# Sixteen-head attention: q held as four zero-padded copies, so the first scores run over all 128 rows of the array

## The chip, the cores and the metric

One Trainium2 chip, one of its cores. The metric is device time of one execution in microseconds (us), the median of several runs. Engines are named as in the profile: PE (TensorE matmuls), PEld (its weight loads), DVE (VectorE), ACT (ScalarE), POOL (GpSimd), SP (the queue that starts most transfers).

## What is computed

The reference is four layers on x of shape (32, 128, 128), each an attention and a feed-forward with a residual. The change touches the attention of layer 0 ("cross") and of layer 2 ("masked"). Cut to what matters, with b the 32 batch items:

```python
h = layernorm(x)                                # 32 x 128 x 128
q, k, v = h @ wq.T + bq, ctx @ wk.T + bk, ctx @ wv.T + bv
q, k, v = split into 16 heads of 8
score = einsum('bhqd,bhkd->bhqk', q, k) / sqrt(8)
out = softmax(score) @ v
x = x + out @ wo.T + bo                         # layer 0
# layer 2: no biases, no wo; where the mask is false all scores of a query are -1e9
```

## The kernel before

All matrices of one batch item are 128 by 128, so an item is one tile. The kernel runs six phases in turn: cross attention ("a0", with the routing of the first experts in its later ticks), attention with one head ("a1"), experts ("f1"), masked attention ("a2"), self attention ("b2", causal, with routing), and an eight-head attention ("a3"); expert phases stand between. The function `attention16` builds cross, masked and self attention; `causal` is true for self attention alone.

Every engine's program is written out by hand as a loop over ticks (`unrolled`), and engines meet by semaphores. In a tick several items are in flight, each at its own stage: `item(F)` is normalised, turned and projected, `item(L)` gets its first scores, `item(L + 1)` has its operands stacked, `item(L + 2)` gets its second scores and its exponentials, `item(L + 3)` its values, `item(O)` its output. So one tick advances one item through each stage, and a phase is 32 ticks and a few more to fill and drain. The order of an engine's work within a tick is the order of the calls in `tensor`, `vector`, `scalar` and `pool`.

The scores are computed twice. First, queries in the partitions of PSUM, only for the maximum of each row: `pe_scores` (L463) multiplies q turned (`qT`, head dimension in partitions) with `kx`, which holds k turned four times, each copy masked to one head of each group of four. Heads lie 8 to a group of 32 rows: 16 heads are four groups of 32 partitions with four heads each. A matmul of L463 takes the 32 rows of one group and gives the scores of its four heads (128 by 512, one bank of PSUM); `half` 0 and 1 do two groups each. `v_max` on DVE (L716) reduces a half. Second, keys in the partitions, for the exponentials: `pe_scoresT` (L478) with `kS` and `qS`, with the maximum and the low part of k and q carried in extra rows; `a_exp` on ACT (L954) reads them.

What a tick does on the engines around the change, outside self attention:

- DVE: `v_kx` (L708, makes kx from PSUM), statistics and normalisation (L288), `v_max` half 0, the values (L724, L726), `v_qkv` (L602 in cross, L605 and after in masked; reads the projections), the residual, `v_max` half 1.
- ACT: `a_qT` (L917, copies q turned from PSUM to `qT`, once `s_kx` says that kx is made), `a_qS` (L931, four copies of 32 rows each), `a_hT` (L941), in later ticks of cross a second turned tile (L2468), `a_kS` (L923), `a_exp` twice.
- PE: turns of q and k (L424), stacks (L430), values (L494) of the first pair, the turn of h (L404), L478 half 0, L463 half 0, values of the second pair, the projections (L415, L416, which wait for `a_hT`), the output (L519 or L521), L463 half 1, L478 half 1.

`qT` has a slot for each of four items (RING), `kx` for two. POOL zeroes some tiles at the start (L869 to L875); `n_pad` counts these, and PE, DVE and ACT wait for that count once, ahead of their first tick.

Of the kernel before, what the change touches and what calls it, by code (L numbers as in the profile page):

```python
# [13 lines left out]
F32 = mybir.dt.float32  # L14
F32R = mybir.dt.float32r
# [7 lines left out]
B, T, D, C = 32, 128, 128, 96  # L23
RING = 4
# [22 lines left out]
def counted_from(before):  # L47


    def at(sem, value):  # L50
        return value + before.get(sem.name, 0)
    return at


def due(value):

    return not isinstance(value, int) or value > 0
# [7 lines left out]
def unrolled(last):  # L65

    def tick(t):
        return lambda lag: Item((t - lag) // RING, (t - lag) % RING) if 0 <= t - lag < B else None
    for t in range(B + last):
        yield tick(t)  # L70


def build(nc, a, out):
    ctx = ExitStack()
    with ctx:
        def sb(name, shape, dt=F32):
            return ctx.enter_context(nc.sbuf_tensor(name, shape, dt))
# [3 lines left out]
        def sem(name):  # L81
            if name not in sems:
                sems[name] = ctx.enter_context(nc.semaphore(name))
            return sems[name]
# [15 lines left out]
        def weight(phase, name, shape, place=None):  # L100
# [108 lines left out]
        vx = sb("vx", [T, RING, 4 * 136])  # L209
        sum_cols = [vx[:, :, 128 * j:128 * j + 128].rearrange("p r (g c) -> p r g c", c=32)  # L210
                    [:, :, :, (16, 17, 0, 1)[j]:(16, 17, 0, 1)[j] + 1] for j in range(4)]
        qT = sb("qT", [D, RING, T], F32R)
        kx = sb("kx", [D, 2, 4, T], F32R)
        kS = sb("kS", [128, 2, 4, T], F32R)
        qS = sb("qS", [128, 2, 4, 4, T], F32R)
# [23 lines left out]
        S_ps, ST_ps = PS[:, 0:2, :], PS[:, 2:4, :]  # L239
        TP = [PS[:, 4, :], PS[:, 5, :]]  # L240
        FR, OB = PS[:, 6, :], PS[:, 7, :]
# [67 lines left out]
        def attention16(p, before, kind, post=None):  # L309
            at = counted_from(dict(reached))  # L310
            has_bias, masked, causal = kind == "cross", kind == "masked", kind == "self"
# [16 lines left out]
            s_qkv, s_qkf, s_v = sem("qkv"), sem("qkf"), sem("v")  # L328
            s_hi, s_lo = sem("hi"), sem("lo")
            s_pad = sem("pad")  # L330
            n_pad = 3 if kind == "cross" else 2 if masked else 0
            s_turn, s_kx, s_qT = sem("turn"), sem("kx"), sem("qT")
            s_tk, s_kS, s_tq, s_qS = (sem(n) for n in ("tk", "kS", "tq", "qS"))
            s_s, s_mx = sem("s"), sem("mx")
# [117 lines left out]
            def pe_scores(e, it, half):  # L452
                if half == 0:
                    e.wait_ge(s_qT, at(s_qT, it.n + 1))
                    e.wait_ge(s_kx, at(s_kx, it.n + 1))
                if due(2 * it.n + half):
                    e.wait_ge(s_mx, at(s_mx, 2 * it.n + half))
                if causal:
                    for i in range(2):
                        e.matmul(S_ps[:, i, :], ident_r[:, :], causal_q[:, :], start=True, stop=False)  # L460
                for i in range(2):
                    r = 32 * (2 * half + i)
                    m = e.matmul(S_ps[:, i, :], qT[r:r + 32, it.s, :],  # L463
                                 kx[r:r + 32, it.s % 2, :, :].rearrange("p j t -> p (j t)"),
                                 start=not causal, stop=True)
                m.then_inc(s_s, 1)

            def pe_scoresT(e, it, half):
# [354 lines left out]
            def g_low(e, it):  # L823
                e.wait_ge(s_hi, at(s_hi, it.n + 1))
                for which, place in ((0, 2), (1, 1)):
                    e.tensor_tensor(parts[:, it.s, which, :, place, :], qk[:, it.s % 2, which, :, :],  # L826
                                    parts[:, it.s, which, :, 0, :].bitcast(F32), ALU.subtract).then_inc(s_lo, 1)

            def g_rsqrt2(e, it):

                n = 4 * it.n
                if due(it.n - RING + 1):
                    e.wait_ge(s_h, at(s_h, it.n - RING + 1))
                e.wait_ge(s_rs, at(s_rs, it.n + 1))
                e.tensor_tensor(ms2[:, it.s, :], mv[:, it.s, 1:2], rstd[:, it.s, :], ALU.mult).then_inc(s_ms, 1)
                e.wait_ge(s_ms, at(s_ms, n + 1))
                e.tensor_tensor(ve3[:, it.s, :], ms2[:, it.s, :], rstd[:, it.s, :], ALU.mult).then_inc(s_ms, 1)
                e.wait_ge(s_ms, at(s_ms, n + 2))
                e.tensor_tensor(ms2[:, it.s, :], ve3[:, it.s, :], eps_t[:, 1:2], ALU.add).then_inc(s_ms, 1)
                e.wait_ge(s_ms, at(s_ms, n + 3))  # L840
                e.tensor_tensor(rstd2[:, it.s, :], ms2[:, it.s, :], neg_half[:, 0:1], ALU.pow).then_inc(s_ms, 1)
# [20 lines left out]
            def pool(e):  # L862
                if kind != "cross":
                    before(e)

                if n_pad >= 2:
                    e.memset(parts[:, :, :, :, 3, :].rearrange("p r a h d -> p (r a h) d").bitcast(F32), 0.0)\  # L869
                     .then_inc(s_pad, 1)  # L870
                    e.wait_ge(s_pad, at(s_pad, 1))
                    e.memset(parts[:, :, 1, :, 3, 0:1].rearrange("p r h o -> p r (h o)").bitcast(F32), -1.0)\
                     .then_inc(s_pad, 1)
                if kind == "cross":
                    e.memset(qS[:].bitcast(F32), 0.0).then_inc(s_pad, 1)  # L875
                    before(e)
                    e.wait_ge(consts_ready, N_CONSTS)
                e.wait_ge(sem(p + "weights"), 16 * n_loads[p[:2]])
                if causal:
                    for item in unrolled(last):  # L880
                        if it := item(0):
                            rsqrt(e, it)
                        if it := item(1):
                            g_rsqrt2(e, it)
                        if it := item(F + 2):
                            g_low(e, it)
                        if it := item(F):
                            g_rsqrt3(e, it)
                        if it := item(O):
                            g_add_y(e, it)  # L890
                        if it := item(F):
                            g_bias_y(e, it)
                        if post:
                            post["g_route"](e, item, O)
                    return
                for item in unrolled(last if post else L + 3):
                    if it := item(0):
                        rsqrt(e, it)
                    if projected and (it := item(1)):
                        g_bias(e, it)  # L900
                    if it := item(F + 1):
                        g_low(e, it)
                    if it := item(L + 3):
                        normed(e, it)
                    if post:
                        post["g_route"](e, item, O)
# [7 lines left out]

            def a_qT(e, it):
                e.wait_ge(s_kx, at(s_kx, it.n + 1))
                e.copy(qT[:, it.s, :], FR[:, 0:T]).then_inc(s_qT, 1)  # L917

            def a_kS(e, it):
                if due(2 * (it.n - 1)):  # L920
# [1865 lines left out]
```

## Time and profile before

| | us |
|---|---|
| median of 3 runs | 1939.77 |
| lowest and highest | 1925.66, 1943.82 |
| the profiled execution | 1926.84 |
| its span (first to last instruction) | 1925.0 |
| PE busy | 1568.2 (81%) |
| DVE busy | 1325.2 (69%) |
| ACT busy | 957.4 (50%) |
| POOL busy | 858.9 (45%) |

A view of the profile gives the start and the length of an instruction, and in brackets how long its engine was idle ahead of it and what ended the idle time ("<-PE PS L463": a PE instruction of line 463 that wrote PSUM). Instructions of one group that follow each other stand in one row, as x2 or x4, with the time from the first start to the last end. PEclk is the granted clock of TensorE as a share of 2.4 GHz.

### The profile page before, as it was taken

The numbers are of one execution on the slowest core, as the hardware profiler recorded it, in microseconds if no ns is written. First come the engines' busy times: TensorE is split into PE (matmuls) and PEld (weight loads), VectorE is DVE, ScalarE is ACT, GpSimd is POOL, SyncE is SP. The second block draws the span as 40 slices with busy tenths as digits, with TensorE's granted clock in tenths as the row PEclk, the third lists the DMA queues.
The fourth block names the chain that finished last, engine by engine and source line by source line (L and its number), as shares of the span: only waits on it lengthen the run. The fifth ranks groups of instructions, "written<-read, shape, count | busy, mean of one in ns | idle before, by whom it ended". The sixth has DMA issues, their size and how long they took to land. (4 is left out here: it accounts for less than half of the span.)

```text
span 1925.0 us, 37548 instructions
## 1 busy us (share of the span) xinstructions
PE 1568.2 (81%) x11614; PEld 1201.0 (62%) x11614; DVE 1325.2 (69%) x4215; ACT 957.4 (50%) x1953; POOL 858.9 (45%) x1432
## 2 busy tenths in 40 slices
PE   5998994978699889888886888888849699999840
PEld 3665663976587777655553455555549599888730
DVE  4678774338878777677774688888647488888522
ACT  2567652533343333277774677777725244444310
POOL 2335544346410000122233777788554555565426
PEclk9779766987899999799996799999969799999965
DMA  6647301741000000000000000000038000000043
GB/s 194 223 139 252 126 11 62 255 131 40 28 1 2 1 1 1 4 7 9 9 7 1 1 1 2 3 7 9 10 103 258 26 13 14 18 20 20 11 146 87
DMA packets 60786, 108.35 MB, mean 56 GB/s; under 512 B 11715, under 2 KB 49620, under 8 KB 59796
## 3 DMA queue, kind: packets, MB, share of 16 engines
q1 hardware_dynamic: 54452, 93.45, 15.3%
q0 software_dynamic: 6144, 12.60, 2.1%
q8 instruction: 92, 1.51, 0.3%
q14 instruction: 98, 0.80, 0.1%
HBM read 89.49 MB, written 52.17 MB: 74 GB/s over the span
## 5 line engine op out<-in xcount | busy, mean ns | idle before, releaser
L716 DVE TENSOR_REDUCE parts<-PS 128x8 fp32r<-128x1024 f32 x192 | 234.5, 1221 | 133.0 <-PE PS L463 132.8
L954 ACT ACTIVATE P<-PS 128x1024 f32<-128x1024 f32 x192 | 198.3, 1033 | 107.0 <-PE PS L478 107.0
L931 ACT CAST qS<-PS 32x512 fp32r<-32x512 f32 x384 | 220.7, 575 | 15.3 <-PE PS L430 12.0
L279 POOL TENSOR_TENSOR ve<-mv,eps_t 128x1 f32<-128x1 f32 x160 | 31.9, 200 | 344.7 <-DVE mv L275 344.3
L1788 DVE SCALAR_TENSOR_TENSOR X<-PS,wt,X 128x128 f32 (+1 forms) x480 | 134.4, 344 | 48.8 <-PE PS L1631 39.9
L478 PE MATMUL PS<-qS,kS 128*128 128x512 f32 x384 | 161.7, 479 | 0.6 <-ACT P L954 0.4
L1920 ACT ACTIVATE P<-PS,w_f_b 128x512 f32<-128x512 f32 x128 | 88.0, 687 | 142.0 <-PE PS L1612 140.5
L430 PE MATMUL PS<-ident_r,parts 128*128 128x128 f32 x768 | 132.4, 312 | 27.5 <-issue 14.6
L1631 PEld LDWEIGHTS PS<-w_f_w,P 128*128 128x128 f32 x1024 | 130.0, 193 | 39.8 <-issue 27.9
L1631 PE MATMUL PS<-w_f_w,P 128*128 128x128 f32 x1024 | 141.9, 283 | 13.7 <-DVE X L1788 11.9
L430 PEld LDWEIGHTS PS<-ident_r,parts 128*128 128x128 f32 x768 | 114.2, 220 | 50.9 <-POOL parts L826 26.4
L494 PE MATMUL PS<-P,vx 128*32 128x128 f32 x3072 | 139.3, 306 | 4.4 <-ACT P L954 4.4
L845 POOL TENSOR_TENSOR rrs<-rsq,neg_half 128x20 f32<-128x20 f32 x32 | 115.2, 3599 | 47.8 <-DVE rsq L646 47.2
L463 PE MATMUL PS<-kx,qT 32*128 32x512 f32 x384 | 108.5, 561 | 0.0
L494 PEld LDWEIGHTS PS<-P,vx 128*32 128x32 f32 x3072 | 81.0, 119 | 38.7 <-issue 27.6
L281 POOL TENSOR_TENSOR rstd<-ve,neg_half 128x1 f32<-128x1 f32 x160 | 90.0, 563 | 12.5
L826 POOL TENSOR_TENSOR parts<-qk,parts 128x128 fp32r<-128x128 f32 x192 | 84.7, 461 | 6.3 <-DVE parts L704 5.0
L478 PEld LDWEIGHTS PS<-qS,kS 128*128 128x128 f32 x384 | 71.5, 216 | 22.9 <-ACT P L954 12.2
L1444 POOL TENSOR_TENSOR parts<-ident,mx 128x1024 fp32r<-128x1024 f32 x32 | 60.8, 1899 | 54.5 <-DVE mx L1383 54.5
L463 PEld LDWEIGHTS PS<-kx,qT 32*128 32x128 f32 x384 | 39.7, 204 | 69.9 <-issue 57.5
L1843 POOL TENSOR_TENSOR ve<-mv,eps_t 128x4 f32<-128x4 f32 x8 | 1.6, 200 | 178.6 <-DVE mv L1699 178.6
L1319 PE MATMUL PS<-P 128*128 128x128 f32 x512 | 70.1, 280 | 6.5 <-DVE lgD L2263 2.9
(302 smaller groups left out, 4376.7 us busy)
## 6 DMA issues: line engine op xcount, KB each, us to landing
P<-in_f_blob SPq DMA_DIRECT2D x12, 578.0 KB, 4.0
Y<-in_f_blob SPq DMA_DIRECT2D x11, 578.0 KB, 4.6
ctxT<-in_ctxT SPq DMA_DIRECT2D x128, 48.0 KB, 1.7
tok<-hs SPq DMA_DIRECT2D x46, 128.0 KB, 3.3
hs<-yo SPq DMA_DIRECT2D x46, 128.0 KB, 3.8
P<-in_f_blob SPq DMA_DIRECT2D x12, 450.0 KB, 4.3
Y<-in_f_blob SPq DMA_DIRECT2D x11, 450.0 KB, 4.4
w_f_w<-in_f_w SPq DMA_DIRECT2D x2, 1024.0 KB, 5.6
```

The costliest lines, as they stand in the source:

```text
L281: q.tensor_tensor(rstd[:, it.s, :], ve[:, it.s, :], neg_half[:, 0:1], ALU.pow).then_inc(s_rs, 1)
L430: m = e.matmul(TP[which][:, g * T:(g + 1) * T], parts[:, it.s, which, 4 * g:4 * g + 4, :, :].rearrange("p h c d -> p (h c d)"), ident_r[:, ...
L463: m = e.matmul(S_ps[:, i, :], qT[r:r + 32, it.s, :], kx[r:r + 32, it.s % 2, :, :].rearrange("p j t -> p (j t)"), start=not causal, stop=True)
L478: m = e.matmul(ST_ps[:, i, :], kS[:, it.s % 2, g, :], qS[:, it.s % 2, g, :, :].rearrange("p j t -> p (j t)"), start=not causal, stop=True)
L494: m = e.matmul(OB[32 * g:32 * g + 32, pair * T:(pair + 1) * T], vx[:, it.s, 128 * j + 32 * g:128 * j + 32 * g + 32], P[:, it.s % 2, 4 * g ...
L716: e.tensor_reduce(parts[:, it.s, 0, 8 * half:8 * half + 8, 3, 0], S_ps[:, :, :].rearrange("p i (j t) -> p (i j) t", t=T), AXX, ALU.max)\
L845: e.tensor_tensor(rrs[:, :], rsq[:, :], neg_half[:, 0:n_heads], ALU.pow).then_inc(s_rs3, 1)
L931: m = e.copy(qS[r, it.s % 2, :, j, :], TP[0][r, :].rearrange("p (g t) -> p g t", g=4))
L954: e.activation(P[:, it.s % 2, 8 * half:8 * half + 8, :].rearrange("p h t -> p (h t)"), ST_ps[:, :, :].rearrange("p j n -> p (j n)"), ACT.E ...
L1631: m = e.matmul(YP[(n_steps * b + x) % 2][:, s * T:(s + 1) * T], lhs, w2[:, x, t * D:(t + 1) * D], start=(t == 0), stop=(t == tiles - 1))
L1788: m = e.scalar_tensor_tensor(out=X_s, in0=rows, scalar=wt[:, b, s, x:x + 1], in1=X_s, op0=ALU.mult, op1=ALU.add)
L1920: e.activation(gt[:, (x % 2) * tiles + t, :], ZP[i % 4][:, :], ACT.Gelu if kind == "gelu" else ACT.Relu, bias=b1[:, x, t:t + 1]).then_inc( ...
```

## The change

`qT` becomes a view of a new tile `q_wide` of 128 partitions by 2 slots by 4 copies by 128. In cross and masked attention `a_qT` writes rows 0 to 31 of q into copy 0, rows 32 to 63 into copy 1, and so on: four copies of 32 rows in place of one of 128. All else in `q_wide` stays zero, from a memset that POOL does once. `pe_scores` then takes one whole copy and the whole `kx`, 128 rows, in place of 32 rows of each; the rows outside the group multiply zeros, so the scores are the same. As there are two slots in place of four, `a_qT` also waits until the scores of the item two before are done. Self attention keeps its form (32 rows), with `qT` as a view of the same memory.

```diff
-        qT = sb("qT", [D, RING, T], F32R)
+        q_wide = sb("q_wide", [D, 2, 4, T], F32R)
+        qT = q_wide[:].rearrange("p b g t -> p (b g) t")
...
-            n_pad = 3 if kind == "cross" else 2 if masked else 0
+            n_pad = 4 if kind == "cross" else 2 if masked else 0
...
-                    m = e.matmul(S_ps[:, i, :], qT[r:r + 32, it.s, :],
-                                 kx[r:r + 32, it.s % 2, :, :].rearrange("p j t -> p (j t)"),
-                                 start=not causal, stop=True)
+                    if causal:
+                        m = e.matmul(S_ps[:, i, :], qT[r:r + 32, it.s, :],
+                                     kx[r:r + 32, it.s % 2, :, :].rearrange("p j t -> p (j t)"), start=False, stop=True)
+                    else:
+                        m = e.matmul(S_ps[:, i, :], q_wide[:, it.s % 2, 2 * half + i, :],
+                                     kx[:, it.s % 2, :, :].rearrange("p j t -> p (j t)"), start=True, stop=True)
...
                     e.memset(qS[:].bitcast(F32), 0.0).then_inc(s_pad, 1)
+                    e.memset(q_wide[:].bitcast(F32), 0.0).then_inc(s_pad, 1)
...
             def a_qT(e, it):
                 e.wait_ge(s_kx, at(s_kx, it.n + 1))
-                e.copy(qT[:, it.s, :], FR[:, 0:T]).then_inc(s_qT, 1)
+                if causal:
+                    e.copy(qT[:, it.s, :], FR[:, 0:T]).then_inc(s_qT, 1)
+                    return
+                if due(2 * (it.n - 1)):
+                    e.wait_ge(s_s, at(s_s, 2 * (it.n - 1)))
+                for g in range(4):
+                    r = slice(32 * g, 32 * g + 32)
+                    m = e.copy(q_wide[r, it.s % 2, g, :], FR[r, 0:T])
+                m.then_inc(s_qT, 1)
```

One tick of ACT in cross attention stood like this (q copied, q stacked, h turned, k stacked, two exponentials):

```order
L917 CAST qT<-PS 128x128
L931 CAST qS<-PS 32x4x128 x4
L941 COPY hT<-PS 128x128
L923 CAST kS<-PS 128x512
L954 ACTIVATE P<-PS 128x1024 x2
```

The same tick now (lines of the changed kernel; L929 is `a_qT`, L954 here is `a_hT`):

```order
L929 CAST q_wide<-PS 32x128 x4
L944 CAST qS<-PS 32x4x128 x4
L954 COPY hT<-PS 128x128
L936 CAST kS<-PS 128x512
L967 ACTIVATE P<-PS 128x1024 x2
```

Three more casts stand ahead of the stack of q and the copy of h; nothing else has changed place, on this engine or on another.

## Rows read from the trace of the kernel before

**Rows 1.** Stretches: length, then busy PE, PEld, DVE, ACT, POOL; PEclk, DMA share, GB/s.
```profile
57.00:292.00 235.00, 219.25 (x1671) 149.42 (x1663) 178.87 (x515) 147.45 (x275) 105.25 (x262) 0.76 0.41 140
125.00:196.00 71.00, 62.40 (x591) 41.81 (x589) 63.20 (x193) 50.16 (x96) 38.40 (x96) 1.00 0.69 233
828.00:1020.00 192.00, 169.49 (x1546) 101.76 (x1542) 152.06 (x384) 142.93 (x249) 57.76 (x166) 1.00 0.03 8
```

**Rows 2.** Timeline, one tick of masked attention: start us, length us, engine, instruction, idle before.
```profile
902.84 0.65 DVE L708 TENSOR_TENSOR kx<-PS,jmask 128x512 fp32r<-128x512 f32 x1
...
903.52 0.27 ACT L917 CAST qT<-PS 128x128 fp32r<-128x128 f32 x1 [0.86 <-DVE kx L708]
...
903.68 2.33 ACT L931 CAST qS<-PS 32x512 fp32r<-32x512 f32 x4
...
904.56 0.70 PE L478 MATMUL PS<-qS,kS 128*128 128x512 f32 x2
...
905.19 0.50 PE L463 MATMUL PS<-kx,qT 32*128 32x512 f32 x2
...
905.80 1.23 DVE L716 TENSOR_REDUCE parts<-PS 128x8 fp32r<-128x1024 f32 x1 [1.40 <-PE PS L463]
...
906.04 0.27 ACT L941 COPY hT<-PS 128x128 f32<-128x128 f32 x1
...
906.36 0.30 PEld L415 LDWEIGHTS PS<-w_a_wq,hT 128*128 128x128 f32 x2 [0.37 <-ACT hT L941]
...
906.69 0.60 PE L416 MATMUL PS<-w_a_wkv,ctxT 96*128 96x256 f32 x2
...
907.65 0.29 DVE L605 TENSOR_SCALAR qk<-PS,keep 128x128 f32<-128x128 f32 x1
...
909.81 0.65 DVE L708 TENSOR_TENSOR kx<-PS,jmask 128x512 fp32r<-128x512 f32 x1
```

**Rows 3.** Timeline, a tick of cross attention at half clock.
```profile
247.87 0.69 DVE L708 TENSOR_TENSOR kx<-PS,jmask 128x512 fp32r<-128x512 f32 x1
...
251.05 1.20 PE L478 MATMUL PS<-qS,kS 128*128 128x512 f32 x2
...
252.19 0.79 PE L463 MATMUL PS<-kx,qT 32*128 32x512 f32 x2
...
258.33 0.69 DVE L708 TENSOR_TENSOR kx<-PS,jmask 128x512 fp32r<-128x512 f32 x1
```

**Rows 4.** Groups of instructions by line and form: count, busy us, mean ns, idle before.
```profile
L931 ACT CAST qS<-PS 32x512 fp32r<-32x512 f32 x384 | 220.7, 575 | 15.3 <-PE PS L430 12.0
...
L917 ACT CAST qT<-PS 128x128 fp32r<-128x128 f32 x96 | 25.5, 265 | 67.1 <-DVE kx L708 65.1
```

**Rows 5.** Timeline of ACT in the eight-head attention: casts of 64 rows, then one of 128.
```profile
1528.56 1.19 ACT L1474 CAST qS<-PS 64x512 fp32r<-64x512 f32 x2 [0.36 <-PE PS L1260]
1529.77 0.59 ACT L1477 CAST kx<-PS 128x512 fp32r<-128x512 f32 x1
```

**Rows 6.** Timeline, a tick of cross attention at full clock.
```profile
150.03 0.65 DVE L708 TENSOR_TENSOR kx<-PS,jmask 128x512 fp32r<-128x512 f32 x1
...
154.05 0.60 PE L416 MATMUL PS<-w_a_wkv,ctxT 96*128 96x256 f32 x2
...
154.85 0.41 DVE L602 TENSOR_TENSOR qk<-PS,w_a_bqk 128x256 f32<-128x256 f32 x1
...
157.29 0.65 DVE L708 TENSOR_TENSOR kx<-PS,jmask 128x512 fp32r<-128x512 f32 x1
```

**Rows 7.** Timeline of POOL at the start.
```profile
0.92 0.95 POOL L869 MEMSET parts<- 128x1024 f32 x1
...
13.76 0.18 POOL L279 TENSOR_TENSOR ve<-mv,eps_t 128x1 f32<-128x1 f32 x1 [8.21 <-DVE mv L275]
```

**Rows 8.** Timeline, a tick of masked attention at half clock.
```profile
817.67 0.68 DVE L708 TENSOR_TENSOR kx<-PS,jmask 128x512 fp32r<-128x512 f32 x1
...
825.67 0.69 DVE L708 TENSOR_TENSOR kx<-PS,jmask 128x512 fp32r<-128x512 f32 x1 [0.32 <-PE PS L424]
```

## The prediction

> **What bounds the kernel now.** I read the share of busy time first and dropped it at once: PE leads with 81% of the span, but a tick of these phases is a ring of short steps over three engines. So I went to the stretches by phase, then to the timeline of single ticks. The stretches [rows 1] show two things. Cross attention (57 to 292 us) ran at a mean granted clock of 0.76, that is, about 48% of its time at the lower level of 1.2 GHz; masked attention (828 to 1020 us) ran at 2.4 GHz throughout. And PE's busy share does not tell them apart: 62.40 of 71 us in a full-clock piece of cross and 169.49 of 192 us in masked are both 88%.
>
> A masked tick is 902.84 to 909.81, 6.97 us [rows 2]. Two rings run through it. *Ring A*: DVE goes without a break from `v_max` half 0 to the normalisation of the next h and then waits 1.40 us for PE, which turns h, does L478 and then L463. L463 ends at 905.19 + 0.50 = 905.69 and DVE starts at 905.80, 0.11 us later. This ring sets the 6.97 us. *Ring B*: kx is made, ACT copies q (903.52), stacks q (903.68, 2.33 us), copies hT (906.04), PE projects, and DVE reads the projections at 907.65, from where DVE's chain leads to the next kx. PE waited for hT in this ring (0.37 us ahead of L415), so hT is the last to come there. The projections end at 906.69 + 0.60 = 907.29, and DVE could have begun 0.11 us behind, at 907.40. Ring B has 0.25 us of slack. Whatever delays hT by more than that lengthens the tick.
>
> At half clock PE is the bound: a cross tick is then 10.46 us [rows 3] against 7.26 at full clock [rows 6], with the same work for DVE and ACT.
>
> **The change part by part.** *ACT's casts.* One cast of 128 rows goes, four of 32 rows come, at the head of ring B. A cast of 128 rows costs ring B only 0.16 us, since the next instruction starts that soon behind it (903.52 to 903.68) though the cast lasts 0.27 [rows 2]: successive instructions overlap by 0.11 us. Casts of fewer rows show no such overlap. The four of L931 take 2.33 us at 575 ns each [rows 2, 4], one after another with about 0.01 us between, and hT starts only at 906.04, behind their end at 906.01. The casts of 64 rows in the eight-head attention do the same: two in 1.19 us, and the next starts at 1529.77, behind 1529.75 [rows 5]. Fewer rows do not make a cast shorter: 575 ns for 32 rows by 512, 0.59 us for 128 by 512 [rows 4, 5]. So a cast of 32 by 128 takes what 128 by 128 takes, 265 ns [rows 4], and four take 4 x 0.27 = 1.08 us. The stack of q and hT come 1.08 - 0.16 = 0.92 us later. Bounds: with overlap 4 x 0.16, or 0.48 us later; without, 0.92. I take 0.92, as every row of fewer than 128 rows shows no overlap.
>
> The Trainium skill (ScalarE: Activation LUTs, What ACT_TABLE_LOAD costs) says that back-to-back ACTIVATEs overlap by about 93 ns. The row of 128 rows agrees with 0.11 us, the rows of 32 and 64 do not; by that rule alone the casts would cost 0.48 us, which is the second rival below.
>
> A masked tick becomes 6.97 + 0.92 - 0.25 = 7.64 us, 0.67 more; 32 ticks make **21 us**. In the cross tick of rows 6 the projections end at 154.65 and DVE reads at 154.85: slack 0.20 - 0.11 = 0.09, so +0.83. Where routing work on DVE leaves as much slack as in masked it is +0.67; I take 0.75 for a full-clock cross tick. At half clock ACT's delay is hidden, because PE reaches the projections later than hT.
>
> *PE's scores.* Today the two matmuls of a half run side by side in their 32 rows: 0.50 us for both at full clock, 0.79 at half. Two over 128 rows, as L478, take 0.70 and 1.20 [rows 2, 3]: +0.20 and +0.41 a half. Bounds: 0, if leaving the 32-row form saves as much as the second matmul costs, and 0.23 (0.43 at half clock). I take the L478 rows. At full clock one half lies in ring A, which goes to 7.17, under ring B's 7.64: nothing on top. If ACT's casts overlapped, it would be ring B at 7.20, so this cover holds either way. At half clock both halves are on PE's path: 10.46 + 0.82 = 11.28.
>
> *At nothing:* the memset of `q_wide` is as large as the 0.95 us one of L869, and POOL sits idle for 8.21 us soon behind it [rows 7]; without that cover it costs 0.95 once. The wait for the scores of the item two before is met a tick earlier. It stands ahead of all of ACT's tick, so were it late, hT would be too, by at most what is left of one pair of scores, 0.50 us. Weights are loaded over 128 columns as before.
>
> *The clock in cross.* Half-clock time is 0.48 x 235 = 113 us, some 11 of the 32 ticks at 10.46. If it stays, cross pays 21 x 0.75 + 11 x 0.82 = 25 us. If cross kept 2.4 GHz throughout, those 11 would go from 10.46 to about 7.4 + 0.75 = 8.15 us (7.4 allows for routing): 11 x -2.3 = -25, and the others +16, together -9. No row shows which. Before, the clock fell in cross and not in masked at the same busy share, so a little more or less work can decide; and the change gives PE more streaming, 0.20 us a half against ticks that are 0.7 longer. I take half way: **+8 us**.
>
> The Trainium skill (TensorE: Matmul & The Clock Gate, What's actually happening) says that the throttled state is the default and PE's activity releases it. By that alone longer streaming holds the clock up, the first rival below at 1939 us; the equal busy shares of rows 1 do not bear it out.
>
> Sum against the profiled execution's own 1926.84 us: 21 + 8 = +29, 1956. That execution lies 13 us under the median of 1939.77, and nothing in one trace shows where the others lost it. If it is half-clock time in cross, about half of it stays by the same half way: + 7. Forecast **1963 us**.
>
> **The rivals.** (1) *The clock holds in cross*, and the dearer tick is paid back there: 1926.84 + 21 - 9 = 1939 us, no change. For: the longer streaming. Against: hT comes 0.92 us later while the second pair of values is done only 0.2 later, so PE's longest wait of a tick grows. This is the one on the other side; it decides where fewer than about 3 of 32 cross ticks are left at half clock. (2) *The casts overlap*, as 128-row ones: ring B at 6.97 + 0.48 - 0.25 = 7.20, masked 32 x 0.23 = +7; a full-clock cross tick +0.3, so cross lies between 21 x 0.3 + 9 = +15 and, with the clock held at 7.7 a tick, 21 x 0.3 - 11 x 2.75 = -24, half way -4: with the 7 of the spread 1937 us. Against it stand rows 2 and 5. (3) *Both*: masked +7, cross -24: 1910 us, faster. (4) *The clock falls in masked as well*, by the same longer wait: a half-clock tick there is 8.00 us [rows 8], 8.9 with the casts, against 7.64. With half of the ticks, 16 x 1.3 = +20: 1983 us.
>
> **How the numbers follow.** Forecast 0.46, rival 1 0.26, rival 2 0.09, rival 3 0.08, rival 4 0.11. The forecast's own range is 1948 (clock mostly held) to 1981 (cross +25, the whole 13). The range of 8 in 10 takes in rivals 1 and 2 and most of 4: 1932 to 1990. A measurement of this kernel can tell about 1% (19 us) from no change. Slower by more: most of the forecast and rival 4, 0.55; within: rivals 1, 2 and the forecast's low end less a part, 0.37; faster: rival 3, 0.08.
>
> **What would show it.** Right: four casts of about 0.26 us in a row with no overlap and the stack of q 1.05 to 1.1 us behind the first; DVE's read of the projections waiting for PE L416 in full-clock ticks; masked ticks of 7.6 us; L468 (the scores) 0.70 us a pair. Wrong: casts that start 0.16 us apart; masked ticks still near 7.0; a mean clock in cross above 0.9 with cross shorter than before (rival 1 or 3); a clock under 1 inside masked (rival 4).

## The result: 1.1% slower than before, and 27 us below the forecast

Over 40 runs of each, the changed kernel took 1935.85 us (1931.69 to 1944.39) and the kernel before 1919.35 us (1904.11 to 1960.84); the ratio is 1.0108, with a 95% interval of 1.0094 to 1.0122. The forecast was 1963 us. A ratio, here and below, leaves out the executions that lie over 1.5% above the fastest of their kernel (11 of these 40 of the kernel before, none of the changed one, and three of the six of the last experiment), and the medians and extremes leave out none, so the two can differ a little. The sign of the forecast was right. As a ratio it was 1963 over 1939.77, 1.012, next to the 1.0108 measured, but that is luck: the kernel before lies 20 us below the level from which the prediction started, and two of the terms that were added to it were wrong by 29 and 7 us.

The profiled execution of the changed kernel took 1935.81 us, with a span of 1934.0, close to its median. That of the kernel before took 1926.84. Their difference, 9 us, divides like this. I cut each trace at the first and the last kx of a phase, so the edges of the rows below are those starts; columns as in [rows 1]. The kernel before:

```profile
20.40:285.20 264.80, 245.49 (x1753) 165.68 (x1752) 193.74 (x540) 159.47 (x299) 110.40 (x277) 0.79 0.47 158
803.40:1021.30 217.90, 190.70 (x1625) 115.49 (x1625) 169.25 (x420) 154.00 (x270) 62.48 (x178) 0.94 0.03 7
```

The changed kernel, its own two phases, and then the stretch of masked attention shown in [rows 1]:

```profile
20.40:264.20 243.80, 200.90 (x1752) 144.67 (x1752) 192.77 (x539) 185.16 (x392) 111.23 (x277) 0.99 0.51 172
784.10:1028.50 244.40, 191.17 (x1625) 134.20 (x1625) 173.09 (x419) 180.66 (x363) 62.91 (x178) 0.91 0.02 7
828.00:1020.00 192.00, 150.45 (x1357) 105.09 (x1355) 137.87 (x342) 145.99 (x290) 52.13 (x149) 0.95 0.02 7
```

Cross went from 264.8 to 243.8 us, 21.0 less, and its granted clock from 0.79 to 0.99. Masked went from 217.9 to 244.4 us, 26.5 more, and its clock from 0.94 to 0.91. (The clock is below 1 in masked of the kernel before only at its start: [rows 1] has 1.00 from 828 us on. The changed kernel has 0.95 in that stretch.) All else, from the last kx of cross to the first of masked and from the last kx of masked to the end, took 518.2 + 903.7 us before and 519.9 + 905.5 after, 3.5 more, and I have no cause for these (the clock was 0.90 and 0.89 in the two stretches with either kernel). The sum is -21.0 + 26.5 + 3.5 = +9.0.

So, between these two executions, the change does two opposite things of about the same size: it makes every tick longer, and it gives the clock of cross back. The profiled execution of the kernel before is slower than its median, so the 21.0 us may be more than cross gains as a rule. A masked tick of the changed kernel, for comparison with [rows 2]:

```profile
902.45 0.65 DVE L712 TENSOR_TENSOR kx<-PS,jmask 128x512 fp32r<-128x512 f32 x1
...
903.14 1.06 ACT L929 CAST q_wide<-PS 32x128 fp32r<-32x128 f32 x4 [0.69 <-DVE kx L712]
...
904.22 2.35 ACT L944 CAST qS<-PS 32x512 fp32r<-32x512 f32 x4
...
904.34 0.30 PE L405 MATMUL PS<-ident,h 128*128 128x128 f32 x1 [0.72 <-ACT q_wide L929]
...
905.00 0.63 PE L468 MATMUL PS<-kx,q_wide 128*128 128x512 f32 x2
...
905.74 1.23 DVE L720 TENSOR_REDUCE parts<-PS 128x8 fp32r<-128x1024 f32 x1 [1.72 <-PE PS L468]
906.59 0.27 ACT L954 COPY hT<-PS 128x128 f32<-128x128 f32 x1
...
906.91 0.30 PEld L416 LDWEIGHTS PS<-w_a_wq,hT 128*128 128x128 f32 x2 [0.97 <-ACT hT L954]
...
907.24 0.60 PE L417 MATMUL PS<-w_a_wkv,ctxT 96*128 96x256 f32 x2
...
907.70 0.71 PE L468 MATMUL PS<-kx,q_wide 128*128 128x512 f32 x2
...
907.97 0.35 DVE L609 TENSOR_SCALAR qk<-PS,keep 128x128 f32<-128x128 f32 x1 [0.30 <-PE PS L417]
...
910.19 0.65 DVE L712 TENSOR_TENSOR kx<-PS,jmask 128x512 fp32r<-128x512 f32 x1
```

It lasts 910.19 - 902.45 = 7.74 us, where 6.97 stood. The reader is to see four things. The four casts fill 903.14 to 904.22, 1.08 us, with the stack of q behind them. hT starts at 906.59, 4.14 us behind kx (3.20 before), and PE waits for it. DVE now waits 0.30 us for the projections ahead of L609, a wait that was not there in [rows 2]. And there is a second wait, 0.72 us ahead of the turn of h (L405), which ends with the casts; the scores and the maximum (1.72 us of idle time ahead of it, 1.40 before) come later by it. The two waits are there all through the phase. For DVE's read of the projections, the rows that tell what ended the idle time before it, over the whole of masked, first after, then before:

```profile
L609 DVE TENSOR_SCALAR qk<-PS,keep x31: 350/351/352, 788.7 to 1026.3; 128x128 f32<-128x128 f32 x31
...
  PE PS L417: 11.6, 30
```

```profile
L605 DVE TENSOR_SCALAR qk<-PS,keep x31: 291/294/351, 807.9 to 1019.1; 128x128 f32<-128x128 f32 x31
...
  PE PS L416: 2.9, 3
```

It waited in 30 ticks of 31 (11.6 us), before in 3 (2.9 us). The instruction itself went from a median of 294 to one of 351 ns, which was its longest before.

The tick of cross at full clock, to set beside [rows 6], on DVE of the changed kernel, lasts 160.61 - 152.77 = 7.84 us:

```profile
152.77 0.65 DVE L712 TENSOR_TENSOR kx<-PS,jmask 128x512 fp32r<-128x512 f32 x1
...
158.46 0.43 DVE L606 TENSOR_TENSOR qk<-PS,w_a_bqk 128x256 f32<-128x256 f32 x1 [0.25 <-PE PS L417]
...
160.61 0.65 DVE L712 TENSOR_TENSOR kx<-PS,jmask 128x512 fp32r<-128x512 f32 x1
```

There too DVE waits for the projections (0.25 us). And the group of the casts, by line and form:

```profile
L929 ACT CAST q_wide<-PS 32x128 fp32r<-32x128 f32 x256 | 65.8, 257 | 65.3 <-DVE kx L712 62.9
```

The 256 casts of 32 rows take 257 ns on average, no less than the 265 of a cast of 128 rows [rows 4].

### The profile page after: what moved, and what is told of

Read it like the earlier page. It is cut to its first block and busy times, and to the rows that moved or that the text cites. A ratio compares the mean times of both kernels' runs of the same rounds, so it can differ in the third digit from the quotient of the medians.

```text
span 1934.0 us, 37801 instructions
## 1 busy us (share of the span) xinstructions
PE 1525.1 (79%) x11614; PEld 1200.9 (62%) x11614; DVE 1328.1 (69%) x4215; ACT 1012.5 (52%) x2145; POOL 861.7 (45%) x1433
## 5 line engine op out<-in xcount | busy, mean ns | idle before, releaser
L482 PE MATMUL PS<-qS,kS 128*128 128x512 f32 x384 | 149.9, 446 | 1.0 <-ACT P L967 0.9
L431 PE MATMUL PS<-ident_r,parts 128*128 128x128 f32 x768 | 126.8, 295 | 28.6 <-issue 22.1
L431 PEld LDWEIGHTS PS<-ident_r,parts 128*128 128x128 f32 x768 | 106.3, 203 | 50.9 <-issue 33.3
L498 PE MATMUL PS<-P,vx 128*32 128x128 f32 x3072 | 130.3, 291 | 4.5 <-ACT P L967 4.5
L498 PEld LDWEIGHTS PS<-P,vx 128*32 128x32 f32 x3072 | 76.2, 113 | 44.7 <-issue 34.2
L929 ACT CAST q_wide<-PS 32x128 fp32r<-32x128 f32 x256 | 65.8, 257 | 65.3 <-DVE kx L712 62.9
L468 PE MATMUL PS<-kx,q_wide 128*128 128x512 f32 x256 | 96.5, 461 | 0.1
L482 PEld LDWEIGHTS PS<-qS,kS 128*128 128x128 f32 x384 | 67.2, 200 | 22.2 <-ACT P L967 17.2
```

The lines of the kernel that those rows point to most:

```text
L431: m = e.matmul(TP[which][:, g * T:(g + 1) * T], parts[:, it.s, which, 4 * g:4 * g + 4, :, :].rearrange("p h c d -> p (h c d)"), ident_r[:, ...
L468: m = e.matmul(S_ps[:, i, :], q_wide[:, it.s % 2, 2 * half + i, :], kx[:, it.s % 2, :, :].rearrange("p j t -> p (j t)"), start=True, stop= ...
L482: m = e.matmul(ST_ps[:, i, :], kS[:, it.s % 2, g, :], qS[:, it.s % 2, g, :, :].rearrange("p j t -> p (j t)"), start=not causal, stop=True)
L498: m = e.matmul(OB[32 * g:32 * g + 32, pair * T:(pair + 1) * T], vx[:, it.s, 128 * j + 32 * g:128 * j + 32 * g + 32], P[:, it.s % 2, 4 * g ...
```

## The experiments

After the result, the theory was this. The change is two edits with opposite signs: scores over 128 rows hold the granted clock in cross, and four casts of 32 rows at the head of a tick delay hT, kS and the turn of h. The rivals: the casts alone explain both effects; or the clock held by chance; or the casts aren't what lengthens the tick. Each experiment was timed in five rounds beside the kernel before on the same chip, and a ratio is to the kernel before in those runs. A table of all eleven follows the separate accounts.

**Casts alone.** The changed kernel with the scores back over 32 rows; all else is the change.

```diff
-  m = e.matmul(S_ps[:, i, :], q_wide[:, it.s % 2, 2 * half + i, :],
-               kx[:, it.s % 2, :, :]...
+  m = e.matmul(S_ps[:, i, :], q_wide[r:r + 32, it.s % 2, 2 * half + i, :],
+               kx[r:r + 32, it.s % 2, :, :]...
```

> The four casts of the change, but each matmul of the first scores takes only the 32 rows of its group, as before. Theory 1 (the rows of the scores hold the clock in cross, the casts set the tick): masked ticks stay near 7.7 us, since the casts delay hT as in the changed kernel; the clock of cross falls again, mean under 0.85 between 57 and 270 us; total 1945 to 1970. Theory 2 (the clock is held by the longer tick that the casts bring): cross stays at a mean clock above 0.95, total about 1936. Theory 3 (the tick of masked comes from the dearer matmuls): masked ticks near 7.0 to 7.2.

It took 1982.82 us, ratio 1.0333 (1.0281 to 1.0385): the casts cost more than the whole change does, and more than I had expected, because masked lost the clock too. Its two phases:

```profile
20.50:282.20 261.70, 225.92 (x1749) 154.70 (x1749) 193.30 (x539) 184.65 (x392) 110.99 (x277) 0.86 0.48 161
809.90:1084.90 275.00, 255.13 (x1622) 163.49 (x1623) 174.63 (x420) 180.04 (x363) 62.60 (x178) 0.62 0.02 6
```

A piece of its timeline in masked, from before the clock fell there:

```profile
900.23 0.30 PEld L416 LDWEIGHTS PS<-w_a_wq,hT 128*128 128x128 f32 x2 [1.01 <-ACT hT L954]
...
901.20 0.50 PE L468 MATMUL PS<-kx,q_wide 32*128 32x512 f32 x2
...
905.41 0.30 PE L405 MATMUL PS<-ident,h 128*128 128x128 f32 x1 [0.73 <-ACT q_wide L929]
```

The ticks at full clock have a median of 7.74 us here, the same as with scores over 128 rows. The pair takes 0.50 us here and 0.63 to 0.71 in the changed kernel, and this difference does not reach the tick. PE's two waits on ACT, 1.01 us ahead of the weights of L416 and 0.73 ahead of L405, are those of the changed kernel (0.97 and 0.72). With the same ticks and the same waits, one kernel kept 0.91 in masked and the other 0.62.

**Rows alone.** The kernel before with matmuls over 128 rows of one whole copy of q. It leaves out the zeros outside a group, so what is subtracted from a row of scores is the maximum over sums of four heads' scores.

```diff
-  m = e.matmul(S_ps[:, i, :], qT[r:r + 32, it.s, :],
-               kx[r:r + 32, it.s % 2, :, :]...
+  rows = slice(r, r + 32) if causal else slice(0, 128)
+  m = e.matmul(S_ps[:, i, :], qT[rows, it.s, :],
+               kx[rows, it.s % 2, :, :]...
```

> The scores run over 128 rows, but q is cast once, whole, as before. Left out: the separation of the four groups of heads in the first scores, so the number subtracted per row is the maximum of a sum of four heads' scores. Theory 1: the clock of cross holds (mean above 0.95), masked ticks 7.0 to 7.2 us (the two matmuls in series, 0.2 us more for the wait of DVE), total 1890 to 1912. Theory 2: the clock of cross falls as in the kernel before, total 1915 to 1945. Theory 3: masked ticks near 7.7.

It took 1894.16 us, ratio 0.9881 (0.9834 to 0.9927), and the ticks of masked have a median of 7.00 us where 6.97 stood. Cross gained:

```profile
20.60:251.60 231.00, 199.93 (x1752) 140.07 (x1752) 191.52 (x540) 158.54 (x299) 110.47 (x277) 0.95 0.55 182
772.70:990.50 217.80, 191.65 (x1624) 124.98 (x1625) 169.18 (x419) 153.96 (x270) 62.49 (x178) 0.95 0.03 7
```

So the dearer matmuls lengthen a tick by 0.03 us only, and cross keeps its clock (0.95) without the casts. The four corners: 1919.35 neither, 1894.16 rows alone, 1982.82 casts alone, 1935.85 both.

**One phase at a time.** The change in cross alone, and in masked alone (the condition of the new form is `kind == "cross"`, or `masked`).

> The change in cross attention alone, masked as before. Theory 1, with both phases adding up: cross as in the changed kernel (7.84 us a tick, clock held), masked as before (6.97 us a tick at 2.4 GHz throughout), total 1905 to 1914, under the median of before. If what the changed kernel lost was not in masked, the total stays at 1925 or more.

> The change in masked attention alone, cross as before. Theory 1: masked as in the changed kernel (7.74 us a tick and some short falls of the clock, 26 us more than before), cross as before with its wide spread from run to run: median 1940 to 1955, lowest to highest 20 us apart or more. If masked and cross do not add up, nearer to 1936.

In cross alone it took 1919.14 us, ratio 0.9983 (0.9944 to 1.0021), over the 1905 to 1914 expected: masked, in its old form, had a clock of 0.86 in that profile, of the slowest of its 12 runs (1926.47). In masked alone it took 1941.26, ratio 1.0118 (1.0082 to 1.0154), within the range expected, with less spread (14 us). The two ratios multiply to 1.0101, and the change has 1.0108: by them the loss of the change stands in masked, and in cross the clock about pays for the casts, with little more.

**hT ahead of the stack of q.** If ring B (casts, stack of q, hT, projections, DVE) were the one ring that sets 7.74, moving hT in front of the stack would bring the tick to about ring C, the one through the turn of h.

```diff
  a_qT(e, it)
- a_qS(e, it)
  a_hT(e, it)
  ...
+ a_qS(e, it)
  a_kS(e, it)
```

> The changed kernel, with ACT copying hT ahead of the stack of q. Theory 1 (two rings run through the casts: casts, stack of q, hT, projections; and casts, turn of h, scores, maximum): the first ring opens, the second stays. DVE's 0.30 us ahead of its read of the projections goes, its 1.7 us ahead of the maximum stays; masked ticks 7.74 - 0.30 = 7.44 us at full clock, cross 7.84 to about 7.6; total 1912 to 1922 if the clock holds. Rival (the first ring alone carried the loss): masked ticks 7.0 to 7.2, total 1895 to 1905. Rival (ACT's work as such is the bound): ticks stay at 7.7.

It took 1939.95 us, ratio 1.0076 (1.0051 to 1.01), and masked ticks of 7.67: a miss, and by the number what its last rival said, that ACT's work as such is the bound; the runs below with the same work in another order refute that (7.00). A tick of it shows why:

```profile
901.00 0.30 PE L405 MATMUL PS<-ident,h 128*128 128x128 f32 x1 [0.64 <-ACT q_wide L929]
...
901.39 0.27 ACT L954 COPY hT<-PS 128x128 f32<-128x128 f32 x1 [0.54 <-PE PS L405]
...
901.56 2.34 ACT L944 CAST qS<-PS 32x512 fp32r<-32x512 f32 x4
...
903.92 0.59 ACT L936 CAST kS<-PS 128x512 fp32r<-128x512 f32 x1
...
904.25 0.29 DVE L609 TENSOR_SCALAR qk<-PS,keep 128x128 f32<-128x128 f32 x1
...
904.61 0.30 PE L525 MATMUL PS<-ident,oT 128*128 128x128 f32 x1 [0.89 <-issue]
...
905.41 1.23 DVE L720 TENSOR_REDUCE parts<-PS 128x8 fp32r<-128x1024 f32 x1 [0.18 <-PE PS L468]
```

hT is done early and DVE's wait ahead of L609 is gone. But kS now stands behind the stack, PE's output (L525), which writes the piece of PSUM that kS is read from, starts 0.10 us behind the end of kS (903.92 + 0.59), after 0.89 us of idle time that the trace puts down to issue; the second scores and DVE's second maximum come late in its place (0.18 us of wait). There are three rings from the casts, and I had cut one. In cross the edit made the tick longer, with a median of 8.19 us at full clock (7.84 in the changed kernel): there the copy of the second turned tile stands ahead of the stack of q too, and kS starts 5.27 us behind kx in place of 4.60.

**The turn of h moved as well.** h is turned into another bank of PSUM, so that the turn does not wait for the casts; kS is still behind the stack of q.

```diff
+ hT_ps = FR[:, 0:T] if causal else OB[:, 2 * T:3 * T]
- if due(before_it):
+ if causal and due(before_it):
      e.wait_ge(s_qT, at(s_qT, before_it))
- e.transpose(FR[:, 0:T], h[:, it.s, :], ident[:, :])
+ e.transpose(hT_ps, h[:, it.s, :], ident[:, :])
```

(The projections now carry that wait, the second pair of values waits for hT, and the routing turn stands behind the first scores.)

> As e5_hT_ahead, and h is turned into another bank of PSUM, so that its turn does not wait for the casts of q. Both rings are open and the scores run over 128 rows with exact maxima. Theory 1: masked ticks 7.0 to 7.2 us, cross 7.4 to 7.6, the clock holds in both; total 1893 to 1906, faster than both kernels. Rival (the clock needs the longer tick): half-clock ticks come back in cross or masked, total 1910 or more. Rival (ACT's work as such is the bound): masked ticks stay at 7.4 or more.

It took 1977.82 us, ratio 1.0279 (1.024 to 1.0319), far off. Both of its rivals fit these numbers, a clock that needs the longer tick and ACT's work as the bound; the version with all three rings cut, below, refutes both, with masked ticks of 7.00 us and a clock of 0.93 in cross. Masked ticks came down to 7.42 here, but cross lost its clock:

```profile
20.40:313.50 293.10, 239.48 (x1749) 175.31 (x1750) 194.57 (x539) 186.23 (x392) 110.41 (x277) 0.80 0.43 144
```

The timeline of one of its cross ticks shows ACT copying the second turned tile (L2489) after a wait of 1.55 us for its turn, which this version has put behind the first scores, then the stack of q, and only then kS; PE's output starts 0.11 us behind the end of kS, after 1.87 us of idle time:

```profile
154.84 0.27 ACT L2489 COPY hT<-PS 128x128 f32<-128x128 f32 x1 [1.55 <-PE PS L2140]
155.00 2.34 ACT L952 CAST qS<-PS 32x512 fp32r<-32x512 f32 x4
...
157.36 0.58 ACT L944 CAST kS<-PS 128x512 fp32r<-128x512 f32 x1
...
158.05 0.77 PE L531 MATMUL PS<-w_a_wo,oT 128*128 128x128 f32 x2 [1.87 <-issue]
```

So 128 rows do not hold the clock by themselves in every order of the work.

**Whole casts.** The changed kernel with four casts of 128 rows in place of 32, to price the missing overlap. It leaves out the zeros outside a group, as rows alone does.

```diff
-  r = slice(32 * g, 32 * g + 32)
-  m = e.copy(q_wide[r, it.s % 2, g, :], FR[r, 0:T])
+  m = e.copy(q_wide[:, it.s % 2, g, :], FR[:, 0:T])
```

> The changed kernel with each of the four casts over all 128 rows. Left out: the zeros outside a block, so the number subtracted per row is the maximum of a sum of four heads' scores, as in e2_rows_only. Theory 1 (casts of fewer than 128 rows do not overlap what follows, whole ones do): casts 0.16 us apart, the stack of q 0.64 us behind the first in place of 1.08, masked ticks 7.74 - 0.44 = 7.30 us, total 1902 to 1916. Rival (the missing overlap comes from the target tile or from four casts in a row): casts 0.27 us apart, ticks 7.7, total as the changed kernel.

It took 1907.44 us, ratio 0.9906 (0.9871 to 0.9942), masked ticks of 7.29, as expected. ACT in its masked phase:

```profile
884.07 0.77 ACT L928 CAST q_wide<-PS 128x128 fp32r<-128x128 f32 x4 [0.69 <-DVE kx L712]
884.70 2.35 ACT L943 CAST qS<-PS 32x512 fp32r<-32x512 f32 x4
```

Four casts of four times as many elements end 0.77 us behind the first start, and the stack of q starts at 0.63; with 32 rows it starts at 1.08. A start every (0.77 - 0.27)/3 = 0.17 us for a cast of 0.27, against one every 0.27. The Trainium skill (ScalarE: Activation LUTs, What ACT_TABLE_LOAD costs) says that back-to-back ACTIVATEs overlap by about 93 ns: these 128-row casts agree, with 0.10 us, and the 32-row casts, which have none, do not.

**All three rings cut.** As the run with the turn moved, with ACT's order changed: kS right behind hT, the stack of q between the two exponentials.

```diff
  a_hT(e, it)
  ...
- a_qS(e, it)
  a_kS(e, it)
  a_exp(e, it, 0)
+ a_qS(e, it)
  a_exp(e, it, 1)
```

> As the run with both rings cut, but ACT does hT and kS right behind the four casts, and qS only behind the first exponential, which moves kS some 2.9 us ahead. Theory (three rings from the casts to the maximum of half 1: the stack of q, the turn of h, and kS): all three are cut, so a masked tick is 7.0 to 7.2 us (6.97 before, 7.74 changed), a full-clock cross tick 7.4 to 7.6 with no idle of 1.5 us ahead of PE's output, the clock in cross held above 0.95, total 1893 to 1906, faster than before and than the changed kernel. Rival a: ACT's own work, not its order, is the bound, or qS is now late for the second scores: masked stays at 7.4 or more, total 1915 to 1935. Rival b: the clock falls in cross whatever the order, as with both rings cut (0.78): ticks of 8.5 and more there, total 1930 to 1970.

It took 1894.11 us, ratio 0.9873 (0.9819 to 0.9926): faster than the kernel before and 2.3% (0.9873 over 1.0108) faster than the changed kernel, with the same casts and the same scores; the clock in cross, 0.93, is a little under the 0.95 expected. Its phases, and a masked tick:

```profile
20.70:252.30 231.60, 202.13 (x1751) 144.41 (x1751) 191.06 (x540) 181.66 (x391) 110.46 (x277) 0.93 0.54 181
773.80:992.90 219.10, 193.12 (x1625) 128.92 (x1625) 169.44 (x419) 176.62 (x363) 62.35 (x178) 0.94 0.03 7
```

```profile
900.95 0.65 DVE L720 TENSOR_TENSOR kx<-PS,jmask 128x512 fp32r<-128x512 f32 x1
...
901.63 1.06 ACT L937 CAST q_wide<-PS 32x128 fp32r<-32x128 f32 x4 [0.70 <-DVE kx L720]
...
902.57 0.33 PE L407 MATMUL PS<-ident,h 128*128 128x128 f32 x1 [0.45 <-DVE h L289]
...
902.99 0.27 ACT L962 COPY hT<-PS 128x128 f32<-128x128 f32 x1 [0.30 <-PE PS L407]
903.15 0.59 ACT L944 CAST kS<-PS 128x512 fp32r<-128x512 f32 x1
...
904.54 2.33 ACT L952 CAST qS<-PS 32x512 fp32r<-32x512 f32 x4
...
905.10 0.27 PE L533 MATMUL PS<-ident,oT 128*128 128x128 f32 x1
...
907.95 0.65 DVE L720 TENSOR_TENSOR kx<-PS,jmask 128x512 fp32r<-128x512 f32 x1
```

The tick is 907.95 - 900.95 = 7.00 us. The turn of h waits for h (0.45 us), not for the casts; hT starts 2.04 us behind kx in place of 4.14, kS 2.20 behind it, and PE's output follows its projections without a wait.

**The same order, with the turn in its old place.** Of the three rings only ring C is left.

> As the run before this in ACT's order (casts, hT, kS, first exponential, qS, second), but h is turned into its old place in PSUM, so PE's turn still waits for the four casts. Theory: that wait alone, 0.72 us in the changed kernel, is left; PE's first scores come that much later and DVE's maximum with them, so masked is 7.4 to 7.55 a tick, cross 7.5 to 7.7, total 1908 to 1925: between the run beside it and the changed kernel. Rival: if the turn's wait is not on the path, the time is that of the run beside it to 5 us; if ACT's order is what hurts, it is slower than the changed kernel, over 1936.

It took 1925.39 us, ratio 1.0063 (1.0033 to 1.0093), between the two as expected, a hair over the range given for it. Masked ticks were 7.29, less than the 7.4 to 7.55 expected, those of cross at full clock 7.81, more than the 7.5 to 7.7 expected, and cross kept 0.92 of the clock. The row of DVE's first maximum has the price of the turn's wait: it idles 1.71 us, as in the changed kernel, against 1.40 before, and 6.97 + 0.31 = 7.28.

```profile
898.88 1.23 DVE L720 TENSOR_REDUCE parts<-PS 128x8 fp32r<-128x1024 f32 x1 [1.71 <-PE PS L468]
```

**Is it the order alone?** The kernel before, with that order of ACT and nothing else.

> The kernel before (one cast, 32-row scores) with ACT's new order alone: q, hT, kS, first exponential, qS, second exponential. Theory (the 128-row scores are what holds the clock in cross, and the order only hides the casts, of which there is one here): a masked tick stays 6.95 to 7.0, cross stays partly at half clock (mean 0.7 to 0.9), total 1905 to 1930, the same as before within 1%. Rival: the order is the gain and the form of the scores is not: cross at 0.95 and more with ticks of 7.3, total 1885 to 1900.

It took 1950.2 us, ratio 1.0124 (1.0075 to 1.0173). The order brings nothing to the kernel before, so the rival falls; but it is slower than the theory's 1905 to 1930, since both phases lost clock (0.77 in cross, 0.84 in masked), at ticks that are still 6.97 where the clock is full. I have no cause for that loss.

**The best order with scores over 32 rows.** The edit of the first experiment, made to the fastest version.

> The fastest version (both rings cut, kS early, four casts) with the scores over 32 rows again. At full clock its tick can only be shorter, as a pair of scores is 0.2 us cheaper: masked 6.9 to 7.0. Theory (the 128-row scores hold the clock): the clock falls, in cross to 0.7 to 0.9 and perhaps in masked too, total 1915 to 1975, slower than with 128 rows. Rival: the form of the scores has nothing to do with the clock, and it was the shorter waits of PE: clock held as with 128 rows, total 1880 to 1898.

It took 1985.38 us (1962.42 to 1999.38), ratio 1.0225 (1.0146 to 1.0304), with 6.97 a masked tick at full clock, 0.03 less than over 128 rows, and the clock much lower in both phases. The theory holds and the rival falls; the median lies beyond the 1975 to which I had expected it to go:

```profile
20.60:293.50 272.90, 258.79 (x1751) 173.71 (x1751) 195.71 (x540) 181.75 (x391) 110.22 (x277) 0.74 0.46 154
819.80:1058.40 238.60, 220.50 (x1622) 135.65 (x1623) 171.11 (x419) 177.11 (x363) 62.61 (x178) 0.79 0.02 7
```

All of them together. The clock is PEclk between the first and the last kx of a phase, as in the rows above; the tick is the median from kx to kx over those masked ticks in which the clock was full throughout.

| kernel | us | ratio, 95% interval | clock, cross | clock, masked | masked tick |
|---|---|---|---|---|---|
| before (32 rows, one cast) | 1919.35 | | 0.79 | 0.94 | 6.97 |
| before, kS early | 1950.20 | 1.0124 (1.0075 to 1.0173) | 0.77 | 0.84 | 6.97 |
| casts alone (32 rows) | 1982.82 | 1.0333 (1.0281 to 1.0385) | 0.86 | 0.62 | 7.74 |
| casts, three rings cut (32 rows) | 1985.38 | 1.0225 (1.0146 to 1.0304) | 0.74 | 0.79 | 6.97 |
| rows alone (128 rows) | 1894.16 | 0.9881 (0.9834 to 0.9927) | 0.95 | 0.95 | 7.00 |
| whole casts (128 rows) | 1907.44 | 0.9906 (0.9871 to 0.9942) | 0.99 | 0.95 | 7.29 |
| the change (128 rows) | 1935.85 | 1.0108 (1.0094 to 1.0122) | 0.99 | 0.91 | 7.74 |
| the change, hT ahead | 1939.95 | 1.0076 (1.0051 to 1.01) | 0.99 | 0.95 | 7.67 |
| the change, hT ahead, turn moved | 1977.82 | 1.0279 (1.024 to 1.0319) | 0.80 | 0.96 | 7.42 |
| the change, kS early | 1925.39 | 1.0063 (1.0033 to 1.0093) | 0.92 | 0.91 | 7.29 |
| the change, kS early, turn moved | 1894.11 | 0.9873 (0.9819 to 0.9926) | 0.93 | 0.94 | 7.00 |
| change in cross alone | 1919.14 | 0.9983 (0.9944 to 1.0021) | 0.97 | 0.86 | 6.97 |
| change in masked alone | 1941.26 | 1.0118 (1.0082 to 1.0154) | 0.86 | 0.90 | 7.73 |

## Why the prediction missed

*The step that failed most: the clock in cross, "I take half way: +8 us".* The clock did not go half way, it held, 0.99 in the profile, and cross was 21.0 us shorter: 29 us less than forecast, more than the whole miss of 27, as the other steps cancel in part. That is the first rival, to which the prediction gave 0.26; its 1939 us is 3 us from the median measured, which is luck in part, as its cross is 12 us too dear, its masked 5.5 too cheap, and the 3.5 of the rest are not in it. The prediction had no row to choose by: it set PE's longer streaming against PE's longer wait, and took the middle. Two signs that it had named as wrong appeared, a clock above 0.9 in a shorter cross and a clock under 1 inside masked. Three pairs of kernels that differ only in the matmuls of the first scores decide it: before and rows alone, casts alone and the change, the best order over 32 and over 128 rows. In each the 128-row form is faster, by 1.2%, by 2.2% (1.0333 over 1.0108) and by 3.6% (1.0225 over 0.9873). Cross has the higher clock over 128 rows in each pair, and masked in the last two (in the first it is 0.94 and 0.95), though the masked ticks at full clock are the same to 0.03 us. These clocks are of one profiled execution each, but the mean clock of a whole execution, on record for every run, orders the pairs in the same way, with no run over 32 rows above one over 128: 0.858 to 0.906 for the kernel before and 0.906 to 0.916 for rows alone beside it, 0.846 to 0.864 for casts alone and 0.892 to 0.911 for the change, 0.832 to 0.859 and 0.905 to 0.918 for the best order. Shown is therefore that in these orders of the work the form of the scores moves the clock. Not shown is how: PE's busy share fell with the change (in 828 to 1020 us from 169.49 of 192 us to 150.45), so the share does not tell it. The Trainium skill (TensorE: Matmul & The Clock Gate, What's actually happening) says that the throttled state is the default and that PE's activity releases it. Whether streaming over 128 rows is more of that activity than over 32 no run here measures, so the pairs neither bear this out nor speak against it. The version with the turn moved and kS late (0.80 in cross, over 128 rows, against 0.93 with kS early) shows that the order of the work counts too.

*The held case was sized too dear as well.* The prediction gave it -9 in cross, by ticks of 8.15 us; they are 7.84, and 32 x 0.3 = 10 us is most of the difference from -21.

*The step "+ 7" for the spread.* The prediction took the 13 us between the profiled execution and the median of three as half-clock time, half of which stays. Three runs were too few to take a level from: over 40 runs the median is 1919.35, below the profiled execution, not above it. Most executions of the kernel before follow their clock (beside one set of experiments from 1916.44 us at a mean of 0.902 to 1941.05 at 0.880), though a few do not (1961.02 at 0.898 and 1959.74 at 0.897 beside two others), but the changed kernel keeps its clock (1931.69 to 1944.39 over all of its 40), and its profiled execution is its median to 0.1 us. The 7 should have been nothing.

*Ring B: right in mechanism, a little short.* The casts do not overlap and take 1.08 us, as forecast; hT is 0.94 us later (0.92 forecast); DVE's read is late by 0.71 (0.67 forecast) and costs 0.06 more in itself (351 ns against 294): 0.67 + 0.04 + 0.06 = 0.77 us, and 7.74 in place of 7.64. With 31 ticks that is 24 us of the 26.5 measured (21 forecast); the rest I put down, without a run that shows it, to the short falls of the clock in masked, which the prediction had only as a rival.

*What the prediction did not see: two more rings behind the casts.* The turn of h waits for the casts (22.7 us in 30 of 31 masked ticks), and kS stands as late as hT, with PE's output behind it. Neither showed in 7.74, as ring B was the longest, so the forecast of the tick came out near. But what is late next it had not asked: cut ring B and 0.07 us come back, not the 0.3 that I expected of that run. The runs size them: ring C alone 7.29, ring C and kS 7.67, kS alone 7.42, none 7.00.

*PE's scores at nothing in the tick: right, by a cover that was not needed.* 0.63 to 0.71 us a pair against 0.70 forecast, and ticks of 7.74 with either form; but ring A was to grow by 0.20 us to 7.17, and in rows alone, where nothing covers it, the tick is 7.00. *The clock falls in masked as well* (rival 4, 1983 us): in a small part in the changed kernel, and far more in casts alone, another kernel, whose 1982.82 meets the rival's number by chance: its half-clock masked ticks have a median of 9.70 us, not 8.9, as the 8.00 of [rows 8] is of the third tick of the phase, before all stages are filled. *Rivals 2 and 3, the casts overlap:* they do not; made to overlap by using all 128 rows, they give 1907.44, and rival 3 had forecast 1910 for casts that overlap and a clock that holds.

Put together by the prediction's own sum: 1963 - 29 (clock in cross) - 7 (spread) + 5.5 (masked) + 3.5 (the rest of the program) = 1936.

*Still open:* what about a 128-row matmul holds the clock, why ACT's early kS costs the kernel before its clock, and the 3.5 us outside the two phases.

## What to carry to other kernels

Where a phase runs at a clock under 1, price an edit twice, at either level, and ask of each edit to PE whether it changes the form of its matmuls: here the dearer matmul cost 0.03 us a tick at most and won 1 to 4% by the clock. ACT's copy of 32 rows was here no shorter than one of 128 (257 against 265 ns) and did not overlap the next, so if such copies must be added, look for every consumer behind them on the same engine and on the same piece of PSUM, and move it ahead of work that is not due; cutting one ring of three brought 0.07 us a tick, cutting all three 0.74. And do not take a level from three runs when they spread by 1%.

## What the runs showed of the hardware that was not expected

- In the orders of work tried, scores over 128 rows raised the granted clock of the phase in which they run against scores over 32 rows, at equal full-clock ticks: 0.94 against 0.79 (masked) and 0.93 against 0.74 (cross) in the pair with the best order, 0.91 against 0.62 in masked of the pair with the changed order.
- ACT's casts of 32 rows start every 0.27 us and those of 128 rows every 0.17, so that four casts of all 128 rows end sooner (0.77 us) than four of 32 (1.06).
- The clock of a phase that an edit does not touch can differ from one kernel to another: masked in its old form had 0.94 in the kernel before and 0.86 with the change in cross alone, in one profiled execution of each. Whether the edit or the spread between executions did that is not shown.
